# Self and cross attention of a three-stage decoder layer: 96-row score stacks become two 64-row halves, with the mask product issued one chunk ahead

## The chip, the cores and the metric

The kernel runs on one core of one Trainium2 chip. A core has TensorE (PE, with its weight loads shown as PEld), VectorE (DVE), ScalarE (ACT), GpSimd (POOL) and SyncE (SP), which run side by side and meet at semaphores. The metric is device time in microseconds (us), smaller is better: 505.26 us before, the median of three runs (500.19 to 511.88).

## The reference

It is one decoder layer on `x` of 8 batches, 256 tokens and 128 features, with 16 heads of 8 features: three residual blocks, each on a layer norm of `x`.

```python
def reference(x, ctx_1024, ...):
    # self: causal attention, q/k/v/o with low-rank additions
    x = x + self_attn(_layernorm(x), ...)
    # cross: keys and values from ctx, only |i - j| <= 64 is attended
    x = x + cross_attn(_layernorm(x), ctx_1024, ctx_1024, ...)
    # class: tokens are split in two classes by a cosine against g_info; a token attends
    # to its own class and to the first 5 tokens, the first 5 take the mean over both classes
    x = x + class_attn(_layernorm(x), ...)
    return x
```

The class block takes a minimum and a maximum over all tokens of all batches, so it can start only when the cross block is done.

## The kernel before, in words

A **unit** is one stage of one batch: eight self units, eight cross units, two idle ones, eight class units. A unit has two **halves** of eight heads. All engines walk the same list of slots (`for g in SLOTS`) with eight places `p` each. In slot `g`, half `g` makes its scores, exponentials and values, one head at each place, while half `g + 2` makes its first products, from which row maxima are taken.

**Stack.** Queries and keys are split into three bf16 parts, and six products of parts make a float32 score. The six parts of all 8 features of a head lie one under the other as 48 rows. In self and cross units they stood in `stk` (two units deep), rows 0 to 47; rows up to 95 are zero, and rows 96 to 98 hold ones on the key side and the three parts of the negated maxima on the query side. Products of `stk` therefore span 96 or 99 rows of the array. Class units use `stc` (three units deep): even heads in rows 0 to 63, odd heads in rows 64 to 127, eight slots for sixteen heads. Their products span 50 or 53 rows of one 64-row half of the array.

**First products** (`first_pass`, L600 to L657). A chunk is one PSUM bank of `ps_a`, three of which go round. For self: two chunks "tile0" (four heads, 128 columns each) and four "tile1" (two heads, 256 columns each) per half; for cross: eight chunks "window" (one head, two tiles of 192 columns). A chunk opens with the product of `identb` and a mask (`mask_c` L633 and L638, `mask_w` L643: 128 rows, 512, 256 or 384 columns), and the key products (L629) are added to it. Before a chunk PE waits until the one three back has been reduced (`max_taken`); DVE reduces each chunk at L989.

**Scores** (`second_pass`, L566 to L586): two matmuls per head into one of two banks `ps_b` (L584), 256 and 128 columns for self, 192 and 192 for cross. ACT takes the exponential (L924), POOL masks it (L1205, L1211), `values_pass` (L674) multiplies with the values. In class units `both_passes` (L600) alternates a scores tile of one half-array (L592) with a first-product tile of the other (L598).

**SP's queue** runs in order: in slot `g` the maxima of half `g + 1` go out and back (L475, L491), then the stack of half `g + 3` is loaded (L457), then the parts of a later unit are stored, six DMAs (L503). Class stacks are loaded by L448, two DMAs each.

**Bench tasks** (transposes, projections, L688 to L809) stand on PE between the places; `PLACES` sets at which place each is done.

Of the kernel before, what the change touches and what calls it, by code (L numbers as in the profile page):

```python
# [24 lines left out]
def layer_kernel(nc: bass.Bass, x, ctx_1024, L0_attn_wq, L0_attn_aq, L0_attn_bq, L0_attn_wk, L0_attn_ak,  # L25
# [14 lines left out]
    MROW = 96  # L40
    KA = MROW
    KB = MROW + 3
    NM = NT * HH + 1
    HP = NH // 2
    PH = HH // 2
# [150 lines left out]

    def max_chunks(g):
        if g < 0:
            return []
        k = kind(g // 2)  # L200
        if k == SELF:
            return ([("tile0", 4 * i) for i in range(HH // 4)] + [("tile1", 2 * i) for i in range(HH // 2)])
        if k == CROSS:
            return [("window", i) for i in range(HH)]
        if k == CLASS:
            return [("full", i ^ 1) for i in range(HH)] + [("reg", 0)]
        return []
# [7 lines left out]
    def max_part(g, p):  # L215

        c = max_chunks(g)
        if g == 0:

            return [(i, c[i]) for i in range(len(c))] if p == 7 else []  # L220
        lo, hi = len(c) * p // 8, len(c) * (p + 1) // 8
        return [(i, c[i]) for i in range(lo, hi)]

# [7 lines left out]
    with ExitStack() as ctx:  # L231
# [32 lines left out]
        stk = sb("stk", [P, 2, NH, 2, S], BF16)  # L264
# [62 lines left out]
        vv_zero = sem("vv_zero")  # L327
# [8 lines left out]
        stack_ready = [sem(f"stack_ready{i}") for i in range(4)]  # L336
# [8 lines left out]
        class_consts, stc_ones = sem("class_consts"), sem("stc_ones")  # L345
        class_stack = [sem(f"class_stack{i}") for i in range(6)]
# [40 lines left out]
        def stack_sem(g):  # L387

            return class_stack[g % 6] if kind(g // 2) == CLASS else stack_ready[g % 4]

        def stack_count(g):

            if kind(g // 2) == CLASS:
                return 16 * 4 * (class_no(g) // 6 + 1)
            return 16 * sum(1 for gg in range(g % 4, g + 1, 4) if live(gg // 2))
# [12 lines left out]
        def class_buf(g):  # L408
            return (g // 2 - CLASS0) % 3
# [12 lines left out]
        def _(sp):  # L422
# [13 lines left out]
            def stacks(g):  # L436
                u, h0, buf = g // 2, HH * (g % 2), (g // 2) % 2

                sp.wait_ge(parts_stored, NSTORE * (part_order[u] + 1))
                if kind(u) == CLASS:  # L440
                    buf = class_buf(g)
                    if kind((g - 6) // 2) == CLASS:
                        sp.wait_ge(scores, HH * (half_no[g - 6] + 1))
                        sp.wait_ge(filled, turn("reg_scores", g - 6) + 1)
                    sp.wait_ge(stc_ones, 6)
                    src = part_scr[u].rearrange("t (d h a) s q -> a (t d) h s q", d=HD, a=2)
# [904 lines left out]
```

## Time and profile before

| | before |
|---|---|
| median of three runs | 505.26 us (500.19 to 511.88) |
| the profiled execution, its own time | 504.97 us |
| its span, first to last instruction | 503.2 us |
| PE busy | 419.7 us, 83% |
| DVE busy | 360.0 us, 72% |
| ACT busy | 288.8 us, 57% |
| POOL busy | 163.3 us, 32% |
| 40 to 320 us (self and cross), PE busy | 251.42 of 280 us |
| 321 to 361 us (hand-over to class) | PE busy 19.34 of 40 us |
| 361 to 503 us (class) | PE busy 125.25 of 142 us |

A row of the timeline gives start, length, engine, line, operation, tile written and tiles read, rows*columns of the array, shape of the moving operand, and a count when several were merged. Lengths of matmuls overlap, since they are pipelined. How long a matmul occupies the array is read from the distance between two starts: 384 columns at the full clock take 0.16 us.

### The profile page before, as it was taken

How to read it: one execution, taken by the hardware profiler on the slowest of the kernel's cores; microseconds unless marked ns; L12 is line 12 of the kernel's file. 1: busy time of each engine (PE TensorE's matmuls, PEld its weight loads, DVE VectorE, ACT ScalarE, POOL GpSimd, SP SyncE). 2: the span in 40 equal slices, each digit the busy share in tenths (PEclk: the TensorE clock that was granted, in tenths of full speed). 3: DMA queues.
4: the chain of work that ended last, by engine and by line, in shares of the span. 5: the costliest groups of instructions: out<-in, count | busy, mean ns of one | idle time of the engine just before them, and what ended most of it. 6: DMA issues, size and time to landing. Idle time of an engine off the chain costs nothing.

```text
span 503.2 us, 13282 instructions
## 1 busy us (share of the span) xinstructions
PE 419.7 (83%) x4724; PEld 264.2 (52%) x4738; DVE 360.0 (72%) x934; ACT 288.8 (57%) x667; POOL 163.3 (32%) x302
## 2 busy tenths in 40 slices
PE   4468989798998998899899987643798998899886
PEld 3246666566666666567667665321244444444442
DVE  4276768587766786978988974635888869888922
ACT  2216666676676575676576656620266757676763
POOL 4902334643333354645646555410000000000000
PEclk9998999999999999999999999855588879999989
DMA  4454745542543343544555522470211311221000
GB/s 109 107 124 110 158 96 140 120 92 74 129 99 79 87 101 82 136 106 121 136 130 129 129 68 66 107 145 6 69 38 37 81 47 40 80 61 36 17 14 12
DMA packets 63156, 44.28 MB, mean 88 GB/s; under 512 B 10034, under 2 KB 61556, under 8 KB 61556
## 3 DMA queue, kind: packets, MB, share of 16 engines
q1 hardware_dynamic: 62564, 43.21, 35.7%
q8 instruction: 39, 0.64, 0.6%
q10 hardware_dynamic: 528, 0.22, 0.2%
q14 instruction: 25, 0.20, 0.1%
HBM read 22.62 MB, written 20.53 MB: 86 GB/s over the span
## 4 chain that ended last, share of the span: by engine, by line
PE 48%; DVE 16%; DMA 15%; issue 9%; ACT 6%; SPq 4%; POOL 3%; ACTq 0%; POOLq 0%; DVEq 0%
PE ps_v L674 11%; DMA stk<-part_scr 10%; DVE nm L989 7%; PE ps_b L592 6%; PE ps_a L629 4%; PE ps_b L584 4%; DMA max_scr<-mt 3%; PE bench L761 2%; PE bench L736 2%; PE ps_a L643 2%; SPq L503 2%; ACT pr L924 2%; PE bench L771 2%; PE bench L737 2%; PE bench L753 2%
## 5 line engine op out<-in xcount | busy, mean ns | idle before, releaser
L989 DVE TENSOR_REDUCE nm<-ps_a 128x2 f32<-128x512 f32 (+2 forms) x368 | 218.1, 627 | 50.3 <-PE ps_a L629 39.8
L924 ACT ACTIVATE pr<-ps_b 128x384 f32<-128x384 f32 (+1 forms) x384 | 196.2, 530 | 75.4 <-PE ps_b L584 39.4
L674 PE MATMUL ps_v<-pr,vv 128*32 128x256 f32 (+2 forms) x1536 | 92.7, 361 | 2.8 <-POOL pr L1211 2.0
L584 PE MATMUL ps_b<-stk 99*128 99x192 bf16 (+2 forms) x512 | 84.5, 248 | 6.1 <-ACT pr L924 3.9
L629 PE MATMUL ps_a<-stk 96*128 96x192 bf16 (+2 forms) x512 | 80.8, 250 | 6.3 <-DMA stk<-part_scr 5.7
L1211 POOL TENSOR_SCALAR_AFFINE_SELECT pr<-pr 128x256 f32<-128x256 f32 (+1 forms) x128 | 63.7, 530 | 43.2 <-ACT pr L924 43.2
L1205 POOL TENSOR_SCALAR_AFFINE_SELECT pr<-pr 128x1024 f32<-128x1024 f32 x32 | 35.2, 1101 | 77.5 <-ACT pr L924 77.5
L674 PEld LDWEIGHTS ps_v<-pr,vv 128*32 128x32 f32 x1536 | 41.8, 112 | 33.0 <-issue 13.8
L598 PE MATMUL ps_a<-stc 50*128 50x256 bf16 x256 | 51.7, 306 | 5.5 <-DMA stc<-cls_t 3.4
L629 PEld LDWEIGHTS ps_a<-stk 96*128 96x128 bf16 x512 | 48.7, 100 | 14.4 <-issue 0.8
L592 PE MATMUL ps_b<-stc 53*128 53x256 bf16 x256 | 50.0, 291 | 7.0 <-ACT pr L924 6.1
L584 PEld LDWEIGHTS ps_b<-stk 99*128 99x128 bf16 x512 | 42.7, 98 | 22.5 <-ACT pr L924 10.3
L643 PE MATMUL ps_a<-mask_w,identb 128*128 128x384 bf16 x128 | 42.0, 328 | 10.0 <-DMA stk<-part_scr 8.6
L381 POOL TENSOR_TENSOR nm<-nm 128x17 f32<-128x17 f32 x16 | 3.5, 219 | 137.3 <-DVE nm L989 137.3
L862 ACT ACTIVATE mt<-bench 48x128 bf16<-48x128 bf16 (+1 forms) x48 | 13.0, 270 | 38.9 <-PE bench L701 38.3
L761 PE MATMUL bench<-ident,ot 128*128 128x128 f32 x192 | 30.8, 284 | 4.4 <-DVE hx L1092 2.8
L930 ACT ACTIVATE ot<-ps_v 128x512 f32<-128x512 f32 x48 | 28.7, 597 | 7.2 <-PE ps_v L674 7.2
L592 PEld LDWEIGHTS ps_b<-stc 53*128 53x128 bf16 x256 | 15.7, 97 | 25.9 <-ACT pr L924 15.5
L761 PEld LDWEIGHTS bench<-ident,ot 128*128 128x128 f32 x192 | 20.8, 142 | 13.6 <-issue 6.2
L1227 POOL TENSOR_TENSOR rs<-ve,neg_half 128x2 f32<-128x2 f32 x24 | 16.9, 705 | 33.6 <-DVE ve L1014 23.8
L1041 DVE TENSOR_TENSOR rest<-bench,parts 128x512 f32<-128x512 f32 x16 | 11.0, 689 | 20.7 <-ACT parts L886 20.7
L896 ACT ACTIVATE vv<-bench 128x256 f32<-128x256 f32 x24 | 9.2, 384 | 27.8 <-PE bench L753 27.4
(156 smaller groups left out, 564.3 us busy)
## 6 DMA issues: line engine op xcount, KB each, us to landing
stk<-part_scr SPq DMA_DIRECT2D x32, 384.0 KB, 4.5
part_scr<-parts SPq DMA_DIRECT2D x48, 192.0 KB, 3.1
part_scr<-parts SPq DMA_DIRECT2D x48, 128.0 KB, 2.2
stc<-part_scr SPq DMA_DIRECT2D x32, 192.0 KB
part_scr<-parts SPq DMA_DIRECT2D x48, 64.0 KB, 1.9
stk<-max_scr SPq DMA_DIRECT2D x64, 6.0 KB
ct<-in_ctx_dram SPq DMA_DIRECT2D x8, 128.0 KB, 3.1
out_dram<-xr SPq DMA_DIRECT2D x8, 128.0 KB, 1.9
```

Of the source, the lines that this page charges most:

```text
L584: last = pe.matmul(ps_b[:, i % 2, at:at + b - a], stk[0:KB, buf, h, 1, t * P:(t + 1) * P], stk[0:KB, buf, h, 0, a:b], start=True, stop=True)
L592: return pe.matmul(ps_b[:, i % 2, S * t:S * (t + 1)], stc[r:r + KX, buf, h, 1, t * P:(t + 1) * P], stc[r:r + KX, buf, h, 0, :], start=True ...
L598: return pe.matmul(ps_a[:, no % 3, S * t:S * (t + 1)], stc[r:r + KC, buf, h, 0, t * P:(t + 1) * P], stc[r:r + KC, buf, h, 1, :], start=Tru ...
L629: return pe.matmul(dst, stk[0:KA, buf, h, 0, t * P:(t + 1) * P], stk[0:KA, buf, h, 1, a:b], start=start, stop=True, skip_group_check=True)
L643: pe.matmul(bank[:, 0:2 * WW], identb[:, :], mask_w[:, :, :].rearrange("p a b -> p (a b)"), start=True, stop=False, skip_group_check=True)
L674: last = pe.matmul(ps_v[32 * j:32 * j + 32, quad, a:b], vv[:, buf, t, h, :], pr[:, (i + j) % RING, at:at + b - a], start=(t == 0), stop=Tr ...
L761: last = pe.transpose(bench[:, GV * i:GV * (i + 1)], ot[:, g % 2, q, P * t:P * (t + 1)], ident[:, :])
L924: act.activation(pr[:, i % RING, 0:wd], ps_b[:, i % 2, 0:wd], ACT.Exp, scale=SCALE).then_inc(exp_done, 1)
L930: act.activation(ot[:, g % 2, :, :], ps_v[:, :, :], ACT.Copy).then_inc(ot_ready, 1)
L989: dve.tensor_reduce(dst, src, AX.X, ALU.max, negate=True).then_inc(max_taken, 1)
L1205: pool.affine_select(out=both, in_=both, compare_op=ALU.is_ge, fill=0.0, base=0, pattern=[[0, 4], [0, 2], [1, P]], channel_multiplier=-1). ...
L1211: last = pool.affine_select(out=v, in_=v, compare_op=ALU.is_ge, fill=0.0, base=base, pattern=[[0, 4], [s, m]], channel_multiplier=-s)
```

## The change

- `stk` is gone. Self and cross units use `stc`, three units deep for all stages, in two 64-row halves: even heads in rows 0 to 63, odd heads in 64 to 127. Their scores (L579 of the changed kernel) span 53 rows, their first products (L612) 48.
- A stack is loaded by two DMAs of 192 KB instead of one of 384 KB, as class stacks were. It waits for the scores of the half six back, before four back.
- The mask product keeps its 128 rows. It is issued one chunk ahead: between the two tiles of the chunk before it, or after the scores where a place has no chunk.
- Order at a place: scores 0, scores 1, first product 0 (other half-array than the scores), mask of the next chunk, first product 1. The wait for the stack of half `g + 2` now stands before the scores.
- Self chunks move to places 1, 2, 3, 4, 6, 7 (before: 1, 2, 3, 5, 6, 7).
- At the start DVE fills 2 x 512 words a partition (before 2048, and 1024 on 32), POOL fills five small stacks instead of three large; `mask_w` is made in slot 3; the six fills of `stc` (L1314) in slots 7 to 12 are gone.
- Class units compute what they did.

```diff
+    SELF_STEPS = {1: 0, 2: 1, 3: 2, 4: 3, 6: 4, 7: 5}
...
+    def next_chunk(g, p):
+        g, p = (g, p + 1) if p < 7 else (g + 1, 0)
+        if g < 1 or g not in chunk_base or kind(g // 2) not in (SELF, CROSS):
+            return None
+        c = max_part(g, p)
+        return (g, c[0][0]) if c else None
...
             def stacks(g):
...
-                sp.dma_start(stk[0:CLS, buf, h0:h0 + HH],
-                             part_scr[u].rearrange("t (d h) s q -> (t d) h s q", d=HD)[:, h0:h0 + HH]
-                             ).then_inc(stack_sem(g), 16)
+                src = part_scr[u].rearrange("t (d h a) s q -> a (t d) h s q", d=HD, a=2)
+                for a in range(2):
+                    sp.dma_start(stc[64 * a:64 * a + CLS, buf, p0:p0 + PH],
+                                 src[a, :, p0:p0 + PH]).then_inc(stack_sem(g), 16)
...
-                    last = pe.matmul(ps_b[:, i % 2, at:at + b - a], stk[0:KB, buf, h, 1, t * P:(t + 1) * P],
-                                     stk[0:KB, buf, h, 0, a:b], start=True, stop=True)
+            def scores_tile(g, c, t):
+                r, i, j = HALF * (c % 2), HH * half_no[g] + c, PH * (g % 2) + c // 2
...
+                return pe.matmul(ps_b[:, i % 2, at:at + b - a], stc[r:r + KX, stack_buf(g), j, 1, t * P:(t + 1) * P],
+                                 stc[r:r + KX, stack_buf(g), j, 0, a:b], start=True, stop=True)
...
+            def mask_rows(g, i, qh):
...
+                if qh == 1:
+                    return
+                mask_begun.add(no)
...
+                if no >= 3:
+                    pe.wait_ge(max_taken, no - 2)
...
+                pe.matmul(dst, identb[:, :], tab, start=True, stop=False, skip_group_check=True)
...
+            def first_free(g, i):
+                no = chunk_base[g] + i
                 if i == 0:
                     pe.wait_ge(stack_sem(g), stack_count(g))
...
+                elif no not in mask_begun:
+                    mask_rows(g, i, 0)
...
+            def both_passes(g, p, chunks):
+                second, ahead = g in half_no, next_chunk(g + 2, p)
+                if second:
+                    scores_free(g, p)
+                if len(chunks) == 1 and kind((g + 2) // 2) != CLASS:
+                    i = chunks[0][0]
+                    first_free(g + 2, i)
+                    if second:
+                        scores_tile(g, p, 0)
+                    mask_rows(g + 2, i, 1)
+                    if second:
+                        scores_tile(g, p, 1).then_inc(scores, 1)
+                    first_tile(g + 2, i, 0)
+                    if ahead is not None:
+                        mask_rows(*ahead, 0)
+                    first_tile(g + 2, i, 1).then_inc(max_scores, 1)
+                    return
...
             def clear_stack(g):
-                buf, h0 = g // 2, HH * (g % 2)
-                link(pool.memset(stk[:, buf, h0:h0 + HH].rearrange("p h s q -> p (h s q)").bitcast(F32), 0.0))
-                pool.memset(stk[MROW:P, buf, h0:h0 + HH, 1, :].bitcast(F32), ONE_PAIR).then_inc(stacks_zero, 1)
-                pool.wait_ge(stacks_zero, g)
+                buf, p0 = g // 2, PH * (g % 2)
+                pool.memset(stc[:, buf, p0:p0 + PH, 0, :].bitcast(F32), 0.0).then_inc(stacks_zero, 1)
+                pool.memset(stc[:, buf, p0:p0 + PH, 1, :].bitcast(F32), ONE_PAIR).then_inc(stacks_zero, 1)
```

On PE, three places of a cross unit ran like this before (L584 scores, L643 mask, L629 first products, L674 values, L701 the turn of the maxima):

```order
L584 MATMUL ps_b<-stk 128x192 x2
L643 MATMUL ps_a<-mask_w,identb 128x384
L629 MATMUL ps_a<-stk 128x192 x2
L701 MATMUL bench<-identb,nm 48x128
L584 MATMUL ps_b<-stk 128x192 x2
L643 MATMUL ps_a<-mask_w,identb 128x384
L629 MATMUL ps_a<-stk 128x192 x2
L674 MATMUL ps_v<-pr,vv 32x192 x8
```

The same places in the changed kernel (L579 scores, L612 first products, L604 mask, L737 the turn, L710 values):

```order
L579 MATMUL ps_b<-stc 128x192 x2
L612 MATMUL ps_a<-stc 128x192
L604 MATMUL ps_a<-mask_w,identb 128x384
L612 MATMUL ps_a<-stc 128x192
L737 MATMUL bench<-identb,nm 48x128
L579 MATMUL ps_b<-stc 128x192 x2
L612 MATMUL ps_a<-stc 128x192
L604 MATMUL ps_a<-mask_w,identb 128x384
L612 MATMUL ps_a<-stc 128x192
L710 MATMUL ps_v<-pr,vv 32x192 x8
```

The mask product, the one of the next chunk, now stands between the two 64-row tiles of a chunk; before, it stood ahead of both, among products that all used the full height.

In a self half, on PE, at a place with a chunk and at the place without one, before and after:

```order
L584 MATMUL ps_b<-stk 128x256
L584 MATMUL ps_b<-stk 128x128
L638 MATMUL ps_a<-mask_c,identb 128x2x128
L629 MATMUL ps_a<-stk 128x256 x2
```

```order
L579 MATMUL ps_b<-stc 128x256
L579 MATMUL ps_b<-stc 128x128
L604 MATMUL ps_a<-mask_c,identb 128x2x128
L579 MATMUL ps_b<-stc 128x256
L579 MATMUL ps_b<-stc 128x128
L612 MATMUL ps_a<-stc 128x256
L604 MATMUL ps_a<-mask_c,identb 128x2x128
L612 MATMUL ps_a<-stc 128x256
```

Where a place has no chunk, the mask of the next one now fills it.

## Rows read from the trace of the kernel before

**Rows 1.** The page: busy time by engine, granted clock of PE in 40 slices.
```profile
PE 419.7 (83%) x4724; PEld 264.2 (52%) x4738; DVE 360.0 (72%) x934; ACT 288.8 (57%) x667; POOL 163.3 (32%) x302
PEclk9998999999999999999999999855588879999989
```
**Rows 2.** Stretches: window, its length, busy time of each engine, granted clock, DMA.
```profile
120.00:160.00 40.00, 36.29 (x385) 25.70 (x390) 28.33 (x71) 25.94 (x62) 14.74 (x20) 1.00 0.36 86
240.00:280.00 40.00, 37.19 (x377) 26.78 (x377) 34.68 (x96) 26.50 (x65) 23.17 (x47) 1.00 0.55 136
450.00:503.00 53.00, 44.03 (x660) 22.05 (x660) 31.15 (x85) 32.09 (x74) 1.75 (x8) 0.96 0.09 22
```
**Rows 3.** PE groups by shape: count, busy, mean ns, idle before, its releasers.
```profile
L643 PE MATMUL ps_a<-mask_w,identb 128*128 128x384 bf16 x128 | 42.0, 328 | 10.0 <-DMA stk<-part_scr 8.6 <-DVE nm L989 1.4
L584 PE MATMUL ps_b<-stk 99*128 99x192 bf16 x256 | 41.9, 247 | 1.0 <-ACT pr L924 0.8
L584 PE MATMUL ps_b<-stk 99*128 99x256 bf16 x128 | 35.4, 279 | 5.1 <-ACT pr L924 3.0 <-DMA stk<-max_scr 2.0
L629 PE MATMUL ps_a<-stk 96*128 96x128 bf16 x128 | 13.1, 227 | 6.3 <-DMA stk<-part_scr 5.7
```
**Rows 4.** Timeline of PE, two places of a cross half, no wait.
```profile
205.91 0.33 PE L584 MATMUL ps_b<-stk 99*128 99x192 bf16 x2
206.08 0.33 PE L643 MATMUL ps_a<-mask_w,identb 128*128 128x384 bf16 x1
206.25 0.33 PE L629 MATMUL ps_a<-stk 96*128 96x192 bf16 x2
206.41 0.33 PE L584 MATMUL ps_b<-stk 99*128 99x192 bf16 x2
```
**Rows 5.** Timeline of PE in class units, full clock.
```profile
432.91 0.28 PE L592 MATMUL ps_b<-stc 53*128 53x256 bf16 x1 [0.15 <-ACT pr L924]
432.91 0.28 PE L598 MATMUL ps_a<-stc 50*128 50x256 bf16 x1
433.03 0.27 PE L598 MATMUL ps_a<-stc 50*128 50x256 bf16 x1
433.23 0.36 PE L780 MATMUL bench<-qxs,stc 117*128 117x16 bf16 x8
...
438.53 0.71 PE L771 MATMUL bench<-w,heads_t 128*128 128x128 f32 x4
439.17 0.28 PE L592 MATMUL ps_b<-stc 53*128 53x256 bf16 x1
```
**Rows 6.** Timeline of PE in a cross unit: the same projection, then scores of full height.
```profile
277.82 0.71 PE L771 MATMUL bench<-w,heads_t 128*128 128x128 f32 x4
278.37 0.33 PE L584 MATMUL ps_b<-stk 99*128 99x192 bf16 x2
```
**Rows 7.** Timeline: a stack is issued on SP, PE waits for it.
```profile
207.40 0.32 SPq L457 DMA_DIRECT2D stk<-part_scr  x1
212.10 0.34 PE L643 MATMUL ps_a<-mask_w,identb 128*128 128x384 bf16 x1 [1.17 <-DMA stk<-part_scr]
```
**Rows 8.** Lines L457 and L448 on SP: min, median and max ns of an issue, first and last.
```profile
L457 SPq DMA_DIRECT2D stk<-part_scr x32: 317/318/368, 21.4 to 293.1; - x32
L448 SPq DMA_DIRECT2D stc<-part_scr x32: 308/388/1753, 323.8 to 451.6; - x32
```
**Rows 9.** Timeline of a cross half: DVE away from the maxima, PE waits for it.
```profile
277.59 1.01 DVE L989 TENSOR_REDUCE nm<-ps_a 128x2 f32<-128x384 f32 x2
...
281.22 1.02 DVE L989 TENSOR_REDUCE nm<-ps_a 128x2 f32<-128x384 f32 x2
...
281.83 0.34 PE L643 MATMUL ps_a<-mask_w,identb 128*128 128x384 bf16 x1 [0.30 <-DVE nm L989]
```
**Rows 10.** Timeline of the start: DVE's fill of a stack, its first statistics.
```profile
1.30 1.76 DVE L1162 MEMSET stk<- 128x2048 f32 x1 [1.30 <-PEq L1338]
...
3.34 0.91 DVE L1164 MEMSET stk<- 32x1024 f32 x1 [0.27 <-DVE stk L1162]
...
4.28 0.49 DVE L1007 BATCH_NORM_STATS2 st<-xr 128x6 f32<-128x128 f32 x2
```

More of the change, by code:

```diff
@@ L387, in stack_sem @@
         def stack_sem(g):
-            return class_stack[g % 6] if kind(g // 2) == CLASS else stack_ready[g % 4]
+            return stack_ready[half_no[g] % 6]
         def stack_count(g):
-            if kind(g // 2) == CLASS:
-                return 16 * 4 * (class_no(g) // 6 + 1)
-            return 16 * sum(1 for gg in range(g % 4, g + 1, 4) if live(gg // 2))
+            same = [live_halves[i] for i in range(half_no[g] % 6, half_no[g] + 1, 6)]
+            return 16 * sum(4 if kind(gg // 2) == CLASS else 2 for gg in same)
         def max_count(g):
@@ new lines, in reg_first @@
+            def reg_first(g, i):
+                no = chunk_base[g] + i
+                bank = ps_a[:, no % 3, :]
+                pe.wait_ge(qx_ready, class_no(g) + 1)
+                pe.wait_ge(max_taken, no - 2)
+                for j in range(PH):
+                    last = pe.matmul(bank[32 * j:32 * j + 32, 0:S], qxf[0:64 + KC, (g // 2) % 2, PH * (g % 2) + j, :],
+                                     stc[0:64 + KC, stack_buf(g), PH * (g % 2) + j, 1, :],
+                                     start=True, stop=True, skip_group_check=True)
+                last.then_inc(max_scores, 1)
@@ new lines, in both_passes @@
+            def both_passes(g, p, chunks):
[15 more added lines that the diff above has]
+                    return
+                if second and chunks and kind((g + 2) // 2) == CLASS:
+                    i = chunks[0][0]
+                    first_free(g + 2, i)
+                    scores_tile(g, p, 0)
+                    first_tile(g + 2, i, 0)
+                    scores_tile(g, p, 1).then_inc(scores, 1)
+                    first_tile(g + 2, i, 1).then_inc(max_scores, 1)
+                    chunks = chunks[1:]
+                elif second:
+                    scores_tile(g, p, 0)
+                    scores_tile(g, p, 1).then_inc(scores, 1)
+                for i, chunk in chunks:
+                    if chunk[0] == "reg":
+                        reg_first(g + 2, i)
+                    else:
+                        first_alone(g + 2, i)
+                if ahead is not None:
+                    mask_rows(*ahead, 0)
@@ L970, in take_max @@
             def take_max(g, i, chunk):
-                what, h1 = chunk
+                what, a, j = chunk
                 no = chunk_base[g] + i
```

230 lines of the change are left out of this document (92 added, 138 removed).

## The prediction

> **What bounds the kernel now.** I read the page first, then stretches, then PE's groups by shape, then the order of single starts. PE is the busiest engine, 83% of the span, and its clock is full nearly everywhere but in the hand-over [rows 1]. In self and cross stretches PE is busy 36.3 and 37.2 of 40 us; in cross units DVE comes close, 34.7 of 40 [rows 2]. Busy time overstates a pipelined engine, so the question is whether starts follow each other without a hole. They do: two places of a cross half are 0.50 us apart (205.91 to 206.41), and the five matmuls between have 1152 columns, 0.48 us at the full clock [rows 4]. PE is the bound of these 280 us. What it waits for there is small and counted: before scores, masks and first products it is idle 10.0 + 1.0 + 5.1 + 6.3 = 22.4 us in all, 14.3 of it for the stack loads (8.6 + 5.7), 3.8 for exponentials, 1.4 for DVE, 2.0 once for the first maxima [rows 3]. So what the change adds to PE's stream costs time, less what falls into these 22.4 us and a few similar short ones before bench tasks.
>
> **What a change of form costs.** Class units show it, since they already mix 64-row products with others. The pair L592 and L598 starts together, the next pair 0.12 us later, though each has 256 columns (0.107 us): two half-arrays work side by side [rows 5]. The next product of 117 rows starts 0.20 us after the last 64-row one, 0.09 more than its columns need [rows 5]. The other way round, four projection matmuls are followed by 64-row scores 0.64 us after their start [rows 5], by full-height scores 0.55 us after it [rows 6]: again 0.09. I take 0.095 us for each change between full height and half height, either way.
>
> The Trainium skill says that a change of tiling mode drains TensorE (TensorEngine Tiling (Array Packing), Key Properties), and gives about 128 cycles for a drain (TensorE: Matmul & The Clock Gate, Part 2, Step-by-step). At 2.4 GHz that is an estimate of 0.053 us for one, and 29 us for the 552 counted below, where the rows' price makes 52. The rows decide for the sum; the page's figure goes with the third rival.
>
> **The change, part by part.**
>
> Changes of form. In a chunk the order is now scores, scores, first product, mask, first product: into full height and back, two changes. Bench tasks and other full-height work between places are now entered from and left to 64-row products too, so each such group adds two. Values, turns of the maxima and everything else in narrow columns changed form before as well and adds none. Counted in PE's order, a self unit has 30 more changes than before and a cross unit 43 (29 and 26 instead of 6 and 6); all slots from the first scores on have 552 more. Class slots add none. 552 x 0.095 = **+52.4 us** of stream.
>
> Side by side. In the new order just one pair of neighbours uses different half-arrays: scores tile 1 and first product 0. The second first product and the next place's scores are on the same half, since both parities flip. The pair saves the shorter of the two: 192 columns, 0.08 us, at 112 chunks with cross scores; 128 columns, 0.053 us, at 100 with self scores. **-14.3 us.** A cross place goes from 0.50 to about 0.61 us.
>
> Waits that fill up. A stack is issued at a fixed distance from things early in the slot before and lands 4.7 us later (207.40 to 212.10 [rows 7]), while PE needs it at the end of that slot. The slot before gets 11 to 20 changes, 1.0 to 1.9 us less overlap, so most of the 14.3 us goes; only the longest waits, in the middle of self units, leave a rest: -12. The wait for exponentials comes at the self place that has no chunk; it now gets a mask, and a chunk moved to place 4: -3.5. Short waits before bench tasks and for DVE: -2.5. Together **-18 us**, between -10 and -26. The upper end is all 22.4 plus the bench tasks' share.
>
> The mask's earlier wait. It asks for its bank (the chunk two before has been reduced) before first product 1 of the present chunk, and behind it now stand that product, the next scores and the bench tasks. In effect PE may run two chunks ahead of DVE, not three. DVE leaves the maxima alone for 2.6 us in the first part of every odd cross half (278.60 to 281.22), and even now PE then waits 0.3 us [rows 9]. Two chunks ahead, at 0.6 to 1.1 us a place, it would stand about 0.5 us more in six such halves: **+3 us**, between 0 and +10. The same queue effect holds for the stack wait, which now holds back the first scores of the half; ACT, busy 26.5 of 40 us [rows 2], makes that good, and I cost it at nothing.
>
> Third stack buffer. Before, a stack waited for scores of the half four back, which had ended a slot earlier; it cost nothing and gives nothing. Two DMAs a stack in place of one cost SP 0.39 us each instead of 0.32 [rows 8], some 0.46 us more per half. SP has time, the store of parts behind it waits for ACT. Landing: 0 +- 0.5 us, within the waits above. 0.
>
> Start. DVE's fill, 1.76 + 0.91 us, delays the first statistics to 4.28 us [rows 10]; half as many words remain or fewer, and up to 0.9 us is won; I take 0.5. Against it the first six chunks have twelve changes in a row, with nobody else to wait for: 1.1. **+0.6.** POOL's fills and the window masks move beside waits of POOL, which is busy 32% [rows 1]: 0. Class units: the same instructions, 0; that their stacks share buffers with cross units binds nothing, since they are loaded after the last cross scores are made.
>
> Clock. In class stretches with their 64-row products the clock is 0.96 on average where all is settled, against 1.00 in self and cross [rows 2]. Fewer array rows will now be active there. If self and cross go to 0.96, PE's 280 us grow by some 10; if not, nothing. I take **+1.5**, nearer to 1.00, because the masks, values and bench tasks keep their form.
>
> Sum: 52.4 - 14.3 - 18 + 3 + 0.6 + 1.5 = +25. The profiled execution took 504.97 us, 1.8 more than its span of 503.2, and lies at the median of the runs, 505.26. So **530 us**.
>
> **The rivals.**
>
> 1. *More is lost than PE's own stream.* The bank wait costs its +10, the clock its +10, and only 12 us of waits fill up: 505 + 52.4 - 14.3 - 12 + 10 + 0.6 + 10 = 552. For it: DVE at 87% in cross units. Against: DVE's own load stays the same while the stage gets longer, so it falls behind less.
>
> 2. *Faster.* The change between a 64-row tile and the mask could be free, since the mask's weights are always `identb` and might be taken early, and then the overlap counts alone: 505 - 14.3 + 3 = 494 at the most hopeful, with some waits gone for good since the stream gets shorter only where PE is the bound. The turning point is a price of 14.3 / 552 = 0.026 us a change. Against it: every change in class units shows 0.09, to `qxs`, values, and transposes alike.
>
> 3. *No change.* A change costs 0.05 us, or the hidden part is the larger: 505 + 29 - 14.3 - 18 + 3 + 2 = 507. For it: a drain after a mask that itself runs 0.16 us might overlap; the short wait rows are what I read least surely. The page's drain figure leads here.
>
> 4. *Not what it says:* the pairs do not run side by side where the second has another length. Then 14.3 us are not saved, 544 us; it lies inside the forecast's range.
>
> **How the numbers follow.** The forecast with rival 4 has 0.70, rival 1 0.10, rival 2 0.06, rival 3 0.14. The forecast's own range, from the wait term (-26 to -10) and the bank wait, is 518 to 546. Taking in part of rivals 1 and 3, I give 513 to 549; outside are about 2 in 10. A difference of 2%, 10 us, is what these runs can tell from no change. Faster by more: 0.05, rival 2. Within: 0.14, rival 3. Slower: 0.81.
>
> **What would show it.** In the changed trace, at a cross place without waits, the mask L604 should start 0.17 us after the first product before it (0.08 + 0.09), the next L612 0.26 us after the mask (0.16 + 0.095), and scores tile 1 and first product 0 together; a place should take 0.61 us. Idle time before the mask for stack loads should fall from 14.3 us to a few, and a wait for DVE should appear at it in odd cross halves. The class stretch should keep its 142 us. I am wrong if the mask follows at 0.08 us, if the self and cross stretch grows by less than 10 us, or if the clock in it falls below 0.95.

## The result and the profile after

The changed kernel takes **550.26 us**, median of four runs (545.13 to 576.78); the kernel before took 508.57 beside it (500.19 to 512.13). The ratio is 1.091, with a 95% interval from 1.072 to 1.111. The forecast was 530 us with a range of 513 to 549: the direction was right, the size was not. The profiled execution took 551.03 us, its span is 549.2. Runs of one kernel differ in how long the clock stood at its lower level, so a ratio with an interval leaves out runs more than 1.5% above the kernel's fastest (here those of 576.78 and of 511.88 and 512.13), and where none is given only median and range stand.

The page of the changed kernel: busy time by engine, and the granted clock of PE in 40 slices (answers to [rows 1]).

```profile
PE 480.9 (88%) x4738; PEld 244.8 (45%) x4738; DVE 369.3 (67%) x934; ACT 289.7 (53%) x667; POOL 156.7 (29%) x300
PEclk9999999699999998789969899985557979989999
```

PE is busy for 61 us more, DVE for 9; ACT is as before, PEld and POOL have less. And the clock row has 6, 8, 7, 8, 6, 8 between its eighth slice (96 us) and the hand-over, where the row before had nines alone.

Where the 46 us of span went is seen when both traces are cut at the same places: the first exponentials of the first half, of the first cross half, of the last cross half, and of the first class half. The windows of the kernel before, then of the changed one: window, its length, busy time of PE, PEld, DVE, ACT and POOL with counts, granted clock, DMA share, GB/s.

```profile
37.10:173.10 136.00, 121.89 (x1303) 85.69 (x1314) 98.87 (x245) 87.36 (x203) 53.12 (x69) 0.99 0.48 109
173.10:314.10 141.00, 127.82 (x1317) 91.28 (x1317) 111.89 (x300) 90.89 (x220) 76.51 (x154) 1.00 0.44 108
314.10:361.10 47.00, 25.04 (x153) 12.71 (x151) 27.22 (x81) 13.10 (x28) 8.59 (x18) 0.61 0.38 87
361.10:503.20 142.10, 125.16 (x1871) 61.64 (x1871) 104.53 (x271) 90.91 (x206) 6.56 (x30) 0.91 0.16 41
```

```profile
38.00:191.40 153.40, 146.56 (x1320) 73.79 (x1319) 105.12 (x249) 88.29 (x204) 51.91 (x68) 0.97 0.37 97
191.40:359.70 168.30, 158.57 (x1315) 83.66 (x1314) 116.55 (x298) 91.33 (x220) 76.69 (x154) 0.92 0.33 90
359.70:407.90 48.20, 26.94 (x151) 13.69 (x151) 27.25 (x81) 13.16 (x28) 8.46 (x18) 0.57 0.36 85
407.90:549.20 141.30, 124.45 (x1871) 61.48 (x1871) 104.56 (x271) 90.53 (x206) 6.52 (x30) 0.91 0.16 41
```

The start gives +0.9, the self halves +17.4, the cross halves +27.3, the hand-over +1.2, class -0.8: together 46.0. In the cross halves the clock is 0.92 instead of 1.00; (1 - 0.92) x 168.3 is 13.5 us, half of what was lost there. The self window flatters: the changed trace has no record of the clock before 59 us (the one before: 31 us), and a view shows such time as full. The starts tell otherwise. PE at 46 us, with the clock still at its lower level:

```profile
45.99 0.39 PE L579 MATMUL ps_b<-stc 53*128 53x256 bf16 x1
45.99 0.39 PE L612 MATMUL ps_a<-stc 48*128 48x256 bf16 x1
46.18 0.31 PE L579 MATMUL ps_b<-stc 53*128 53x128 bf16 x1
46.42 0.40 PE L604 MATMUL ps_a<-mask_c,identb 128*128 128x256 bf16 x1
46.75 0.40 PE L612 MATMUL ps_a<-stc 48*128 48x256 bf16 x2
```

The mask has 256 columns and the next product starts 0.33 us after it; at the full clock that step takes 0.22, as later in the same trace:

```profile
99.39 0.28 PE L604 MATMUL ps_a<-mask_c,identb 128*128 128x256 bf16 x1
99.61 0.28 PE L612 MATMUL ps_a<-stc 48*128 48x128 bf16 x2
```

The new order in a cross half at the full clock (answers to [rows 4]), and further down a bank wait with what followed it:

```profile
220.60 0.25 PE L579 MATMUL ps_b<-stc 53*128 53x192 bf16 x1
220.61 0.25 PE L612 MATMUL ps_a<-stc 48*128 48x192 bf16 x1
220.69 0.24 PE L579 MATMUL ps_b<-stc 53*128 53x192 bf16 x1
220.87 0.34 PE L604 MATMUL ps_a<-mask_w,identb 128*128 128x384 bf16 x1
221.13 0.25 PE L612 MATMUL ps_a<-stc 48*128 48x192 bf16 x1
...
223.02 0.34 PE L604 MATMUL ps_a<-mask_w,identb 128*128 128x384 bf16 x1
...
223.64 0.34 PE L604 MATMUL ps_a<-mask_w,identb 128*128 128x384 bf16 x1
...
225.52 0.34 PE L604 MATMUL ps_a<-mask_w,identb 128*128 128x384 bf16 x1 [0.92 <-DVE nm L1017]
...
227.56 0.50 PE L604 MATMUL ps_a<-mask_w,identb 128*128 128x384 bf16 x1
228.00 0.35 PE L612 MATMUL ps_a<-stc 48*128 48x192 bf16 x2
```

Two 64-row products start together; the mask follows the last of them by 0.18 us (192 columns are 0.08), the next product follows the mask by 0.26 (384 columns are 0.16); two places without other work are 0.62 us apart. At 225.5 PE waits 0.92 us for DVE, and from 226 to 237 the granted clock is at its lower level: mask to product now takes 0.44 us. Not every such wait is followed by a fall. Of the six of 0.87 to 0.92 us, those at 207.8, 225.5 and 273.9 are, by 3.4, 10.3 and 10.2 us at the lower level; the ones at 251.5, 299.9 and 323.7 are not. (The cross halves' fourth low stretch, 304.8 to 308.2, comes behind a wait of 0.40.) The wait without a fall looks the same:

```profile
251.49 0.34 PE L604 MATMUL ps_a<-mask_w,identb 128*128 128x384 bf16 x1 [0.92 <-DVE nm L1017]
```

One of PE's groups by shape, and one of its waits (total, times, longest), of the changed kernel (answers to [rows 3]):

```profile
L579 PE MATMUL ps_b<-stc 53*128 53x256 bf16 x384 | 87.8, 293 | 10.4 <-ACT pr L953 7.1 <-DMA stc<-part_scr 2.3 <-DVE nm L1017 0.8
```

```profile
PE ps_a L604 <- DVE nm L1017: 7.0, 10, 0.9
```

Of 14.3 us of stack waits 2.3 are left. Bank waits are 7.0 us, where there were 1.4.

DVE's timeline before that wait (answer to [rows 9]): it leaves the maxima from 222.3 to 224.9.

```profile
221.28 1.01 DVE L1017 TENSOR_REDUCE nm<-ps_a 128x2 f32<-128x384 f32 x2
...
224.90 1.02 DVE L1017 TENSOR_REDUCE nm<-ps_a 128x2 f32<-128x384 f32 x2
```

### The profile page after: what moved, and what is told of

Same layout as the page of the kernel before. It is cut to its first block, busy times and chain, and to the rows that moved or that the text cites. A ratio compares the mean times of both kernels' runs of the same rounds, so it can differ in the third digit from the quotient of the medians.

```text
span 549.2 us, 13299 instructions
## 1 busy us (share of the span) xinstructions
PE 480.9 (88%) x4738; PEld 244.8 (45%) x4738; DVE 369.3 (67%) x934; ACT 289.7 (53%) x667; POOL 156.7 (29%) x300
## 4 chain that ended last, share of the span: by engine, by line
PE 64%; DVE 16%; issue 8%; ACT 4%; DMA 4%; SPq 2%; POOL 2%; ACTq 0%; DVEq 0%; POOLq 0%
PE ps_v L710 13%; PE ps_b L579 12%; PE ps_a L604 9%; PE ps_a L612 7%; DVE nm L1017 7%; PE bench L797 3%; PE bench L772 3%; PE bench L789 2%; PE bench L773 2%; DMA stc<-part_scr 2%; PE bench L807 2%; POOL pr L1238 2%; PE bench L742 1%; PE bench L803 1%; ACT pr L953 1%
## 5 line engine op out<-in xcount | busy, mean ns | idle before, releaser
L1017 DVE TENSOR_REDUCE nm<-ps_a 128x2 f32<-128x512 f32 (+2 forms) x368 | 221.2, 627 | 70.8 <-PE ps_a L612 67.2
L612 PE MATMUL ps_a<-stc 48*128 48x192 bf16 (+3 forms) x768 | 151.8, 282 | 5.5 <-DMA stc<-cls_t 3.4
L579 PE MATMUL ps_b<-stc 53*128 53x256 bf16 (+2 forms) x768 | 139.5, 271 | 11.6 <-ACT pr L953 8.3
L710 PE MATMUL ps_v<-pr,vv 128*32 128x256 f32 (+2 forms) x1536 | 96.7, 373 | 2.0 <-POOL pr L1238 2.0
L579 PEld LDWEIGHTS ps_b<-stc 53*128 53x128 bf16 x768 | 50.0, 97 | 63.7 <-issue 29.0
L612 PEld LDWEIGHTS ps_a<-stc 48*128 48x128 bf16 (+1 forms) x768 | 50.6, 97 | 47.7 <-issue 33.5
L710 PEld LDWEIGHTS ps_v<-pr,vv 128*32 128x32 f32 x1536 | 42.9, 115 | 32.3 <-issue 13.4
L604 PE MATMUL ps_a<-mask_w,identb 128*128 128x384 bf16 x128 | 44.9, 351 | 7.2 <-DVE nm L1017 7.0
L604 PE MATMUL ps_a<-mask_c,identb 128*128 128x256 bf16 (+1 forms) x96 | 34.5, 359 | 6.3 <-DMA stc<-part_scr 6.1
L1254 POOL TENSOR_TENSOR rs<-ve,neg_half 128x2 f32<-128x2 f32 x24 | 16.9, 705 | 42.3 <-DVE ve L1042 24.8
L604 PEld LDWEIGHTS ps_a<-mask_w,identb 128*128 128x128 bf16 x128 | 12.3, 96 | 29.9 <-issue 15.0
L1140 DVE TENSOR_TENSOR parts<-rest,parts 128x512 bf16<-128x512 f32 x24 | 16.5, 688 | 9.7 <-ACT parts L945 9.6
```

The costliest lines, as they stand in the source:

```text
L579: return pe.matmul(ps_b[:, i % 2, at:at + b - a], stc[r:r + KX, stack_buf(g), j, 1, t * P:(t + 1) * P], stc[r:r + KX, stack_buf(g), j, 0, ...
L604: pe.matmul(dst, identb[:, :], tab, start=True, stop=False, skip_group_check=True)
L612: return pe.matmul(dst, stc[r:r + rows, buf, p0 + j, 0, t * P:(t + 1) * P], stc[r:r + rows, buf, p0 + j, 1, lo:hi], start=start, stop=True ...
L710: last = pe.matmul(ps_v[32 * j:32 * j + 32, quad, a:b], vv[:, buf, t, h, :], pr[:, (i + j) % RING, at:at + b - a], start=(t == 0), stop=Tr ...
L1017: dve.tensor_reduce(dst, src, AX.X, ALU.max, negate=True).then_inc(max_taken, 1)
L1140: dve.tensor_tensor(parts[:, 2, :, :], rest[:, :, :], parts[:, 1, :, :], ALU.subtract).then_inc(parts_ready, 1)
```

## The experiments

There were three suspects: the changes of form, the bank wait, and a clock that falls more easily under half-height products. In what follows the paired kernels are those with the stack in two 64-row halves.

### Masks as two 64-row products

After the change, with tables shifted by 64 rows, so that a mask is two products on half-arrays, side by side. No product of a chunk changes the form.

```diff
-                if qh == 1:
-                    return
...
-                pe.matmul(dst, identb[:, :], tab, start=True, stop=False, skip_group_check=True)
+                pe.matmul(dst, ident3[r:r + HALF, k, :], tab, start=qh == 0, stop=False, skip_group_check=True)
```

> The changed kernel, but each mask product is cut into two of 64 rows (identity and mask rows shifted by 64, on the same half-array as the chunk's own products): the first part one chunk ahead, the second between the two scores tiles. No change of form is left inside a chunk (448 fewer of the 552 added), and each place keeps both half-arrays busy with 768 columns. Theory A (the changes of form cost the time, at 0.10 us each): at most 505 us; the stream loses 448 x 0.10 = 45 us against the changed kernel, and another 30 by the overlap, of which DVE's and the stacks' waits take back most: 490 to 505 us, granted clock near that of the kernel before. Theory C (the clock falls because half-height products keep fewer rows active, whatever the order): the clock in self and cross stays at 0.93 and the time at 510 to 525 us. Theory B (the earlier bank wait and the holes it makes let the clock fall): the wait is still there, clock 0.93 to 0.97, 500 to 515 us.

Measured: 529.15 us (512.33 to 532.27), beside 505.0 (501.61 to 507.84). Traced, self and cross halves:

```profile
36.10:176.00 139.90, 125.15 (x1421) 74.65 (x1416) 102.91 (x249) 85.58 (x204) 55.65 (x78) 0.99 0.40 106
176.00:333.80 157.80, 138.64 (x1426) 85.95 (x1424) 114.26 (x297) 89.64 (x219) 76.73 (x154) 0.86 0.36 96
```

21 us come back in the medians; in the traces it is 13.5 in self (153.4 to 139.9) and 10.5 in cross. None of the three ranges expected holds the median. The cross halves are at a clock of 0.86: without changes of form the bank wait is still there (1.62 us at 205), and in this run the clock still falls. The fastest of the four runs, 512.33 us, had a mean clock of 0.932 over its span, the traced one 0.887 and the kernel before 0.93 to 0.95, so most of what is left above 505 goes with the low clock.

### Changes of form alone

The kernel before, whose first products span 48 rows instead of 96. They thereby count as half height, and nothing else moves. Each of the 224 chunks is entered by a change and left by one.

```diff
-    KA = MROW
+    KA = CLS
```

> The kernel before with one number changed: the first products read 48 rows of the stack instead of 96 (rows 48 to 95 are zero, the result is the same). Order, waits, DMAs and columns stay; each chunk now changes form twice, 448 times in all, and nothing runs side by side. Theory A: 448 x 0.10 = 45 us of stream, some 18 of it in waits that are there: +27 at the full clock, 533 us, and more if the clock falls. Theory B (bank wait first): full clock as before, 525 to 533 us. Theory C (fewer active rows): the first products alone lose rows, clock 0.95 to 1.0, 533 to 545 us.

Measured: 521.73 us (518.8 to 531.68), ratio 1.032 [1.024, 1.039], +17 us.

```profile
39.70:182.60 142.90, 135.29 (x1305) 79.38 (x1317) 101.67 (x245) 87.41 (x204) 53.34 (x69) 1.00 0.45 104
182.60:332.00 149.40, 144.18 (x1317) 82.79 (x1316) 114.63 (x300) 91.24 (x221) 76.92 (x155) 1.00 0.41 102
```

All three theories missed: they gave 525 us or more. The expectation took all 448 changes for new ones. But about 70 chunks are followed by values or by the turn of the maxima, where the form changed before as well, and leaving such a chunk costs no more than it did. Counted over the starts of the two traces, 356 changes are new in these two windows and 21 before them. At 0.095 us the 356 are 34 us of stream for 15.3 us of length, so some 18 (an estimate) fell into what PE waited for before, as the prediction had put it. (Busy time rises by 29.8 us; it holds modelled ends of products and is not the stream.) The price itself is confirmed: mask to first product is 0.26 us at the full clock (222.83 to 223.09), 0.17 in the kernel before.

The clock stays full from 42 us to the hand-over, also behind stack waits of 1.73 us at 93.6 and 1.27 at 163.4. So changes of form alone do not bring it down.

### The mask one chunk ahead alone

The kernel before at full height; only the mask product moves between the two first products of the chunk before.

```diff
+                        if t == 1 and ahead is not None:
+                            mask_of(*ahead)
```

> The kernel before, with only the order of the change: the mask product of the next chunk stands between the first products of this one (full height everywhere, no change of form, no overlap, scores still ahead of the stack wait). Theory A: only the earlier bank wait is paid, +2 to +6 us, 507 to 513 us, clock as before (1.00 in self and cross). Theory B: the bank wait opens holes in odd cross halves in which the clock falls; 515 to 525 us, clock 0.95 to 0.97.

Measured: 517.46 us (514.47 to 519.45), ratio 1.025 [1.018, 1.031], +12.5 us. Self and cross windows, the mask's group, and one wait:

```profile
37.10:175.70 138.60, 123.56 (x1304) 85.97 (x1315) 98.50 (x244) 87.44 (x203) 52.97 (x69) 0.98 0.47 108
175.70:328.40 152.70, 134.96 (x1316) 95.13 (x1316) 114.21 (x299) 91.03 (x220) 76.77 (x154) 0.94 0.40 99
```

```profile
L641 PE MATMUL ps_a<-mask_w,identb 128*128 128x384 bf16 x128 | 44.0, 344 | 10.0 <-DVE nm L1024 10.0
```

```profile
206.34 0.34 PE L641 MATMUL ps_a<-mask_w,identb 128*128 128x384 bf16 x1 [1.62 <-DVE nm L1024]
```

Most of the loss is in the cross halves (141.0 to 152.7; the self halves take 2.6 us more). At full height PE waits longer than in the changed kernel, 1.62 us against 0.92; that it reaches the place sooner would explain it, but no run tests that. Behind each of the four waits over 1.1 us the granted clock is low for 3.4 us (208 to 211 here); behind those of 0.74 to 0.86 it is not. The prediction gave this wait 3 us, at most 10, and nothing of clock; the theory of the bank wait gave this run 515 to 525, and holds.

### The mask back in its old place

After the change, with no mask ahead: scores, scores, mask, first products. The changes of form remain; that pairs start side by side is lost.

```diff
-                second, ahead = g in half_no, next_chunk(g + 2, p)
+                second, ahead = g in half_no, None
...
                     scores_tile(g, p, 0)
-                    mask_rows(g + 2, i, 1)
                     scores_tile(g, p, 1).then_inc(scores, 1)
+                    first_free(g + 2, i)
```

> The changed kernel with the mask product put back in its old place: scores, scores, mask, first product, first product, the bank asked for where it was before. Two changes of form a chunk as in the changed kernel, no overlap of scores and first product, no earlier bank wait. Theory A: the overlap's 14 us are lost and the bank wait's 5 won: 555 to 562 us, clock as in the changed kernel. Theory B: with the bank wait the clock's falls go: 530 to 540 us, clock 0.98 or more in self and cross.

Measured: **612.27 us** (582.38 to 638.53), the slowest of all, against 555 to 562 and 530 to 540 expected: both theories missed. The trace is that of the slowest run, 638.53. From 60 to 220 us PE is busy nearly all of the time, and yet it runs at the lower clock: two scores of 256 columns take 0.43 us. From 225 to 290 the record says so itself, 0.50 with PE busy for 64.5 of 65 us:

```profile
60.00:220.00 160.00, 155.26 (x857) 71.78 (x869) 68.32 (x156) 58.27 (x129) 36.07 (x50) 1.00 0.22 58
225.00:290.00 65.00, 64.53 (x334) 28.47 (x335) 27.05 (x67) 23.59 (x54) 11.93 (x14) 0.50 0.19 51
```

```profile
121.02 0.50 PE L579 MATMUL ps_b<-stc 53*128 53x256 bf16 x2
121.45 0.40 PE L604 MATMUL ps_a<-mask_c,identb 128*128 128x256 bf16 x1
```

(The 1.00 in the first window's row stands for no record; the first one is at 222 us, full for 3.4 us.) So in this run the low clock lasts without an idle PE.

### No mask ahead where DVE is away: three kernels

At places 2 to 6 of the odd cross halves no mask is issued ahead: those of the chunks at places 3 to 7 stand behind the scores and ahead of their own first products. The same in the changed kernel, in the one with 64-row masks, and in the full-height one, where the scores come first anyway and only the first two lines are needed.

```diff
+        if kind(g // 2) == CROSS and g % 2 == 1 and 2 <= p <= 6:
+            return None
...
+                    late = chunk_base[g + 2] + i not in mask_begun
+                    if late and second:
+                        scores_tile(g, p, 0)
+                        scores_tile(g, p, 1).then_inc(scores, 1)
                     first_free(g + 2, i)
-                    if second:
+                    if second and not late:
```

> The changed kernel, but at places 2 to 6 of the odd cross halves the mask is not issued a chunk ahead: it stands behind that chunk's scores and ahead of its first products, where TensorE has other work between the release of the bank and the mask. Theory 1 (the clock falls after the bank wait, and most of what the forecast missed is that low clock): the waits of 0.92 to 1.7 us at place 2 go, no half clock in the odd cross halves, 518 to 535. Theory 2 (half-height products alone bring the clock down, wherever TensorE waits): low stretches stay as many, 545 to 560. Theory 3 (a mask behind the scores is what costs, as when all masks stood there, 612): those 40 chunks out of 256 cost a share of it, 555 or more.

> As the changed kernel, each mask as two 64-row products side by side, so that no product of a chunk changes the form, and at places 2 to 6 of the odd cross halves behind that chunk's scores, not a chunk ahead. Theory 1: the waits of 1.7 us at place 2 go and with them the low clock behind them; the cross halves keep 8.7 us each, total 490 to 508, about the kernel before or a little under it. Theory 2 (low clock wherever half-height products wait): 520 to 535, as with the masks all ahead (529).

> The kernel before, full height, masks a chunk ahead but not at places 2 to 6 of the odd cross halves. Theory 1 (the whole 12 us that the early mask cost there are the bank wait of place 2 and the clock behind it): 503 to 509, as the kernel before, and full clock in the cross halves. Rival (it costs at every chunk, since the bank is wanted sooner everywhere): 512 to 518.

Measured, beside 507.55 us (501.23 to 510.94): 540.92 (537.39 to 547.78), ratio 1.066 [1.059, 1.073]; 509.99 (501.38 to 518.34), 0.999 [0.993, 1.005]; 504.43 (501.8 to 518.08), 0.994 [0.990, 0.998]. Cross halves of the changed kernel with this edit, self and cross of the second, cross of the third:

```profile
200.50:353.20 152.70, 150.81 (x1315) 81.35 (x1314) 114.19 (x297) 90.05 (x221) 76.95 (x155) 0.98 0.37 99
```

```profile
35.90:176.50 140.60, 127.00 (x1419) 75.35 (x1416) 102.64 (x248) 85.52 (x203) 55.63 (x78) 0.99 0.40 106
176.50:316.70 140.20, 126.10 (x1427) 80.12 (x1424) 112.37 (x297) 89.20 (x219) 76.48 (x154) 0.98 0.41 108
```

```profile
175.40:315.20 139.80, 128.09 (x1316) 90.28 (x1316) 112.23 (x298) 90.52 (x221) 76.50 (x154) 1.00 0.44 109
```

In all three the low clock inside the cross halves goes, up to the hand-over. The changed kernel's cross halves fall from 168.3 to 152.7 us, those with 64-row masks from 157.8 to 140.2, the full-height ones from 152.7 to 139.8. So the bank wait with the clock behind it costs 13 to 18 us there. What is left between 152.7 and 140.2, at nearly the same clock, is 12.5 us for the changes of form inside the chunks, less what the cut masks cost or save by themselves: they stream twice the columns and can run beside a product of the other half-array, and no run holds that apart. The first kernel missed its expected 518 to 535. In its trace, of the slowest run (547.78), the self halves took 162.2 us, with the full clock only from 81 us on; one more run, further down, took 532.01 with the full clock from 50 on. The second is no faster than the kernel before, and missed the upper end of 508 by 2 us. The third came out as expected by the first theory, 503 to 509: at full height the wait at these places, with its clock, is all that the early mask costs.

### 64-row masks, none ahead

No form change in a chunk, the order of the kernel before.

```diff
     def next_chunk(g, p):
+        return None
```

> The paired stack with each mask as two 64-row products and no mask issued ahead: the order of every chunk is scores, mask, first products, as before the change. It differs from the run of 612 (same order, masks at full height) only in that no product of a chunk changes the form. Theory 1 (the changes of form, not the half height, keep TensorE busy at the half clock and the rise of the clock late): 500 to 515, the clock up by about 50 us and no lows in the self and cross units. Rival (half-height products by themselves keep the clock down when the mask stands at home): 560 or more. Second rival (moving the mask ahead hides something that a form-free kernel needs too): 515 to 530, with waits of DVE for the first products longer than 0.3 us a chunk.

Measured: 522.8 us (513.14 to 524.15), beside 505.95. Self and cross:

```profile
36.80:191.30 154.50, 145.06 (x1414) 83.13 (x1412) 103.14 (x247) 87.47 (x204) 55.12 (x76) 0.90 0.37 96
191.30:332.60 141.30, 134.71 (x1429) 81.37 (x1429) 112.80 (x299) 89.61 (x220) 76.47 (x154) 1.00 0.40 108
```

The full clock came at 50 us, not at 222, and the cross halves take 141.3 us without a mask ahead. The median is above the expected 500 to 515 and inside the 515 to 530 of the second rival, but that rival's sign is missing: DVE waits 53.7 us for first products, 48.4 in the kernel before, over 368 reductions. What the trace shows instead is the self halves' clock of 0.90: low from 60 to 63, from 94 to 118 us, behind a stack wait of 1.39 us, and from 162 to 166. The fastest run, 513.14 us, had a mean clock of 0.932. So of what the run of 612 us took beyond the kernel before, the largest part goes when the masks are cut to 64 rows (612 against 523 in the medians, 582 against 513 in the fastest runs). And with half-height products and no change of form in a chunk the clock can still fall at a wait.

### The split of the maxima on POOL

The second kernel of the three above, with the split of the cross halves' maxima into three bf16 parts done by POOL instead of DVE.

```diff
-    SPLIT_ON_POOL = (CLASS,)
+    SPLIT_ON_POOL = (CLASS, CROSS)
```

> As the kernel with 64-row masks that are not ahead at places 2 to 6 of the odd cross halves (510), and the split of the maxima of the cross halves is done by POOL instead of DVE. It takes the split from DVE just where the maxima come late. If DVE's work at the end of a half sets the cross halves: 495 to 506. If the split lies on the way to the next half's scores and POOL does it slower: 512 to 530.

Measured: 548.88 us (547.28 to 563.35), ratio 1.088 [1.076, 1.100]. A miss, and worse than its unfavourable case. The wait that came with it, with total, times and longest (1.3 us in all in the kernel without this edit):

```profile
PE bench L744 <- POOL nm L394: 35.4, 17, 3.3
```

```profile
240.01 0.71 POOL L1261 TENSOR_TENSOR rs<-ve,neg_half 128x2 f32<-128x2 f32 x1 [0.70 <-DVE ve L1049]
240.69 0.21 POOL L393 TENSOR_TENSOR nm<-nm 128x16 f32<-128x16 f32 x1
```

The split is short on POOL too, 0.21 us an instruction, but in POOL's order of work it stands behind others: here behind a reciprocal deviation of 0.71 us, which itself waited 0.70 for DVE. PE waits for it with all that stands behind it.

### More full-height work in the self units

The first kernel of the three, with every self mask issued twice into its bank; and once more unchanged, for the spread.

```diff
+                if kind(g // 2) == SELF:
+                    pe.matmul(dst, identb[:, :], tab, start=True, stop=False, skip_group_check=True)
                 pe.matmul(dst, identb[:, :], tab, start=True, stop=False, skip_group_check=True)
```

> The kernel with masks not ahead where DVE is behind (541), and in the self units every mask product is issued twice into its bank, at full height; the second overwrites the first. This adds 64 products of 256 columns and 64 of 512, 20.5 us of TensorE at the full clock, and no change of form. Theory 1 (it is the share of half-height products that keeps the clock half at the start and lengthens its falls): full clock by 50 us or earlier, no fall longer than 3.4 us behind the wait in the seventh half; the self stretch, 162 us in the traced run without the second mask, stays under 172, total 545 to 556. Theory 2 (the changes of form keep it down, or the clock at the start has another cause): half clock until 60 to 80 us and about 10 us behind the seventh half's wait; self stretch 178 or more, total 560 to 570.

> The kernel with masks not ahead where DVE is behind, once more, for the spread of the time at which the clock first becomes full: it was 81 us in its first trace and 59 us in the changed kernel's, which is the same program up to there. If that moment is set by the program's stream alone it is again within a few us of one of them, and the total within 3 us of 541; if by chance on top, it is another one between 45 and 90, and the total moves by half of the difference.

The expectation counts the masks wrongly: there are 32 of 512 columns, not 64, so the second ones add 13.7 us. Measured: 538.98 us (537.11 to 548.79), ratio 1.070 [1.066, 1.074], under both expected ranges (put down by the 6.8 us counted too much, the first theory's would be 538 to 549 and would hold it); and 532.01 in one run of the kernel without them. Self halves of the two:

```profile
41.60:195.70 154.10, 148.12 (x1390) 72.81 (x1402) 104.69 (x247) 87.82 (x203) 52.50 (x69) 1.00 0.37 97
```

```profile
37.80:186.90 149.10, 137.38 (x1306) 71.75 (x1318) 104.16 (x249) 88.13 (x204) 52.18 (x69) 0.99 0.38 100
```

With the second masks the full clock comes at 51 us and stays until 345; without them it came at 81 in the first trace and at 50 in the second, with one fall at 156. So 13.7 us of added work cost nothing in the medians (539 against 541, on different chips), 7 us against the single run beside it, and 5 in the two self windows. That does not tell the theories apart: the added products also fill the waits behind which the clock fell, and the moment of the rise moves by 30 us between runs of one program. That it moves that much is the finding. It came as the second case of the expectation has it: the rise 30.3 us earlier, the time 15.8 us shorter (547.78 to 532.01), half of that.

## Why the prediction was wrong in size

**Changes of form and side by side: right.** The price of a change was 0.10 us out of a 64-row product and 0.10 into one, where 0.095 was taken. The estimate of 0.053 us, worked out from the Trainium skill's drain (TensorE: Matmul & The Clock Gate, Part 2, Step-by-step), is too small for it by half. Counted over the starts, the two windows have 578 more changes than before, where the sum took 552 for all slots from the first scores on; that is 2.5 us. The place took 0.62 us. The third rival fell, and so did the fourth: in the self units first products of 128 columns start with a scores tile of 256 (98.17 and 98.16). Together the sum put 52.4 - 14.3 = 38.1 us of stream into PE. The second trace of the changed kernel without bank waits, 149.1 and 152.7 us long, has PE busy 137.4 + 150.8 in self and cross, against 121.9 + 127.8 before: +38.5. That the two agree so well is in part luck, since busy time is not stream and some of it is low clock in the first 12 us.

**Waits that fill up: right.** The two windows of that trace grew by 24.8 us for 38.1 of stream, so some 13 were filled, or more by what little low clock there is, where 18, between 10 and 26, had been put. 12 of the 14.3 us of stack waits are gone.

**Start and class units: right.** +0.9 us for +0.6; the class stretch keeps its length, 141.3 for 142.1.

**The mask's earlier wait: mechanism right, price wrong.** It comes in odd cross halves where DVE is away for 2.6 us, as said, and PE waits 7.0 us in ten instances, nine of them there. The sum counted only such time, +3, at most +10. What it left out is what the clock does behind the wait. Issued ahead at full height it costs 517.5 - 505 = 12.5 us, and nothing (504.4) once none is issued ahead at five places. In the changed kernel it costs 168.3 - 152.7 = 15.6 us.

**The clock: the step that failed.** The forecast took +1.5 us from the average clock of class stretches, and +10 at most. Measured in the cross halves: 13.5 us. In the self halves the full clock came at 59 us instead of 31, and fell again from 100 to 110. At half speed that is up to 10.5 us from 38 to 59 and 5 for the second stretch, against 1.7 before for 38 to 41; how much of it PE would have waited anyway can't be read off, and forms have to have a share of the 17.4 us too. Without a low clock from 50 us on but for 3.4 us, the self halves took 149.1, 4.3 less than in the changed kernel, and 13.1 more than before. The mistake was to read an average clock as a property of the form of the products: the kernel before with its first products at half height kept 1.00. What the new order brings is a wait in odd cross halves, and it was priced by its length alone. The text's own condition for being wrong, a clock below 0.95 in self and cross, was met: 0.92 in cross, 0.94 over both, and that with the time before 59 us counted as full.

Without its clock term the sum is 505 + 23.7, near 529. The cross halves' clock adds 13.5 (542), and the 9 us that are still missing to 551 are left for the self halves' clock, which is within its bound above; that share is argued from what remains, not measured. The first rival, "more is lost" through the bank wait and the clock, was the case that happened, and it deserved more than 0.10. That its 552 is so near is luck: the clock took more than its 10, the bank wait as such 5.6 instead of 10.

**What stays open.** Why the clock falls and stays low more easily now. Shown is: changes of form do not lower it with the other products at full height, even where PE waits 1.73 us (1.00 at +17 us); behind a wait with full-height products it fell briefly, or not at all (the kernel before waits 2.33 us at 90.4 without a fall); with 64-row products it fell behind shorter waits, for longer, but only behind three of six of the same length, and in the kernel with 64-row masks and none ahead at those places it stayed full behind stack waits of 1.26 us at 223.0 and 1.38 at 298.4. So the length of a wait alone does not decide, and that the bank waits set off the falls is shown by taking them away, in three kernels, not by any single fall. Which property counts, the rows in use, the pace, or the place of the waits in time, none of these runs tells. The run in which PE at the lower clock stayed busy for 160 us speaks for something else than idle time: with the masks at 64 rows the same order rose at 50 us, not at 222.

## What to carry to other kernels

A product of fewer rows is no gain by itself on an engine that is bound by its stream, and each change between full and half height cost 0.1 us here: with two in every place of 0.5 us, count them before anything else, and count only those that were no change before. Where a product is moved ahead, look at what its wait now stands in front of, at the places where the engine that frees its buffer is busy elsewhere; leaving it at home at just those places took back the whole 12.5 us at full height. And cost such a wait with the granted clock behind it, not by its own length alone.

## What the runs showed of the hardware

- A wait of 0.92 us in an otherwise full stretch of half-height products was followed by 10 us at the lower clock (226 to 237), one of 1.35 us at 98 by another 10 (100 to 110), and three more of 0.92 us by none. With full-height products waits of 1.85 us at 90.6 and 1.62 us at 206.3 were followed by 3.4 us, one of 2.33 us by none.
- A change of form from a full-height mask to a 48-row product costs 0.09 us start to start (0.26 against 0.17); going on to values or to the turn of the maxima costs nothing more, since the form changed there before as well.
- PE can be busy for 97% of 160 us and run at the lower clock, in one run of the paired kernel with the full-height mask in its old place, between products of 64 rows; from 225 to 290 us the record has 0.50 with PE busy for 99%.
- When the clock first becomes full moves from 50 to 81 us between two executions of one program.
- The next 64-row product of the other half-array starts with the first scores tile, not with the second as forecast, though it stands behind both in the program (220.60, 220.61, 220.69).
